# Attention on one core: the first score piece of a unit moved a unit earlier on TensorE, beside the last score piece of the unit before it; the second moved between the turned pieces

## The chip, the core and the metric

The kernel runs on one core of a Trainium2 chip. The metric is device microseconds of one execution; a figure with a spread is the median of several executions. Five engines of the core work from instruction streams of their own and meet at semaphores only: TensorE (PE in the rows; its weight loads are PEld), VectorE (DVE), ScalarE (ACT), GpSimd (POOL) and SyncE (SP), which issues the transfers.

## The reference, cut to what matters

Four graph layers follow each other on 4096 nodes with 128 features. The second is attention with 4 heads of 32 features, masked by an adjacency matrix:

```python
q = (x @ Wq + bq).reshape(n, H, C)
k = (x @ Wk + bk).reshape(n, H, C)
v = (x @ Wv + bv).reshape(n, H, C)
attn = jnp.einsum('nhc,mhc->hnm', q, k) / np.float32(np.sqrt(C))
mask = adj == 0.0
neg = jnp.where(mask[None], -jnp.inf, attn)
m = jnp.max(neg, axis=-1, keepdims=True)
...
e = jnp.where(mask[None], 0.0, jnp.exp(neg - jnp.where(all_inf, 0.0, m)))
denom = jnp.sum(e, axis=-1, keepdims=True)
alpha = e / jnp.where(denom == 0.0, 1.0, denom)
out = jnp.einsum('hnm,mhc->hnc', alpha, v)
```

The change touches this layer alone. The layer before it (`layer0`) and the two behind it (`late_layers`) stay as they are.

## The kernel before

The 4096 nodes are 32 blocks of 128 rows, and each block has 4 heads. One head of one block is a **unit**; the 128 units are numbered u = 4·block + head, and the units of a block are called here head 0, head 1, head 2 and head 3. A unit has 4096 columns, cut into four pieces of 1024. For one unit u the work is this; the short names are used from here on:

- **S0 to S3** (line 745, `score`): TensorE makes the scores of a piece with two matmuls of 512 columns. There are two score buffers of PSUM: S0 and S2 write the one, S1 and S3 the other.
- **M0 to M3** (line 882, `mask_part`): VectorE adds the mask, writes the piece to SBUF (`at_probs`) and takes the row maximum.
- **E0 and E1** (line 829, `exponentials`): ScalarE takes the exponential of half a unit (2048 columns) each.
- **T0 to T3** (line 752, `turn`): TensorE transposes a piece as eight blocks of 128x128 into one of two other PSUM buffers. T0 and T2 of a unit share one of them, T1 and T3 the other.
- **C0, C1, C2** (line 834, ScalarE) and **K** (line 892, VectorE): the turned pieces 0, 1, 2 and 3 are copied back to SBUF.
- **V** (line 763, `values`): TensorE multiplies the turned probabilities with the values, 32 matmuls on quarters of the array (64 rows of the trace). They write a corner of the buffer that T0 of this unit used, and the last quarter of them waits for K.
- **tiles** (line 842, `tiles_of`): ScalarE copies the result of V to SBUF. T1 of the next unit writes the buffer in which that result stood, so it waits for tiles (`tiles_out`).
- In a unit of head 0, TensorE also adds up the tiles of the block before (line 771, `add_tiles`) ahead of V; VectorE has some small steps for the block before in heads 0, 1 and 3, the longest in head 1 (line 937), and ScalarE one more small exponential (line 838) in head 2.

Each engine runs an order that is written out by hand in its `unit` function. Scores are made two units ahead (`LEAD`). While unit u is turned:

- TensorE: T0, S0 of u+2, T1, T2, S1 of u+2, T3, S2 of u+2, (add_tiles), V, S3 of u+2.
- VectorE: a transpose of a block of the adjacency matrix (line 900), M0 of u+2, the maximum of u+1 (line 888), M1 of u+2, K, M2 and M3 of u+2.
- ScalarE: C0, C1, C2, then E0 and E1 of u+1, then tiles.

The waits that hold these orders together are in `score` (a score buffer is free when the piece that used it last was masked: line 743, so S0 of a unit waits for M2 of the unit before), in `turn` (line 750, the exponentials) and in `unit` (`tiles_out`, and `wait_copied` ahead of T2, T3 and V: T2 waits for C0, T3 for C1, V for C2).

Of the kernel before, what the change touches and what calls it, by code (L numbers as in the profile page):

```python
# [16 lines left out]
HEADS = 4  # L17
# [537 lines left out]
def attention(nc, t, m, dram):  # L555


    UNITS = HEADS * NB
    LEAD = 2
    WIDE = 2 * CW  # L560
# [8 lines left out]
    with ExitStack() as ctx:  # L569
# [40 lines left out]
        def wait_copied(engine, u, p):  # L610

            if p in BY_DVE:
                engine.wait_ge(dve_copied, len(BY_DVE) * u + BY_DVE.index(p) + 1)
            else:
                engine.wait_ge(act_copied, len(BY_ACT) * u + BY_ACT.index(p) + 1)
# [121 lines left out]
        @block.tensor  # L737
        def _(pe):
            def score(u, h, i, p, first=False):
                if p == 0:  # L740
                    pe.wait_ge(q_loaded[h], 32 * i + 32)
                if not (first and p < 2):
                    pe.wait_ge(masked, PARTS * u + p - 1)
                for c in range(2):
                    last = pe.matmul(scores[p % 2][:, c * CW:(c + 1) * CW], q_in[:, h, :],  # L745
                                     m.k_stack[:, h, p * WIDE + c * CW:p * WIDE + (c + 1) * CW], start=True, stop=True)
                last.then_inc(scored, 1)

            def turn(u, h, p):
                pe.wait_ge(exp_ready, 2 * u + p // 2 + 1)  # L750
                for r in range(PAIR):
                    last = pe.transpose(pair_of(h, p)[:, r * P:(r + 1) * P],  # L752
                                        probs[:, h, p * WIDE + r * P:p * WIDE + (r + 1) * P], m.ident[:])
                last.then_inc(transposed, 1)

            def values(u, h):

                for g in range(G):
                    if g == G - 2:
                        wait_copied(pe, u, 3)  # L760
                    for r in range(GC):
                        part = slice((g * GC + r) * P, (g * GC + r + 1) * P)
                        last = pe.matmul(value_of(h)[r * HC:(r + 1) * HC, :], m.v[:, g * GC + r, h * HC:(h + 1) * HC],  # L763
                                         probs[:, h, part], start=(g == 0), stop=(g == G - 1))
                last.then_inc(tiled, 1)

            def add_tiles(i):

                pe.wait_ge(tiles_out, HEADS * i + HEADS)
                for h in range(HEADS):  # L770
                    last = pe.matmul(added_tiles[:, h * HC:(h + 1) * HC], tiles[:, h, :], m.ident_sum[:], start=True, stop=True)
                last.then_inc(summed, 1)

            def unit(i, h, first=False, last=False):

                u = i * HEADS + h
                scored_ahead = not (last and h >= HEADS - LEAD)

                def ahead(p):
                    if scored_ahead:  # L780
                        score(u + LEAD, (h + LEAD) % HEADS, i + (h + LEAD) // HEADS, p)


                turn(u, h, 0)
                ahead(0)
                if not (first and h == 0):
                    pe.wait_ge(tiles_out, u)
                if h == 1 and not first:
                    pe.wait_ge(out_ready, i)
                turn(u, h, 1)  # L790
                wait_copied(pe, u, 0)
                turn(u, h, 2)
                ahead(1)
                wait_copied(pe, u, 1)
                turn(u, h, 3)
                ahead(2)
                wait_copied(pe, u, 2)
                if h == 0 and not first:
                    add_tiles(i - 1)
                values(u, h)  # L800
                ahead(3)

            last_chunk.turn()
            last_chunk.project()
            pe.wait_ge(*last_chunk.k_stacked_but_one)
            score(0, 0, 0, 0, first=True)
            pe.wait_ge(*last_chunk.q_split)
            score(0, 0, 0, 1, first=True)
            score(0, 0, 0, 2)
            pe.wait_ge(*last_chunk.k_stacked)  # L810
            score(0, 0, 0, 3)
            for p in range(PARTS):
                score(1, 1, 0, p)
            pe.wait_ge(*last_chunk.vs_out)
            for h in range(HEADS):
                unit(0, h, first=True)
            with pe.Fori(1, NB - 1) as i:
                for h in range(HEADS):
                    unit(i, h)
            for h in range(HEADS):  # L820
                unit(NB - 1, h, last=True)
            add_tiles(NB - 1)
# [541 lines left out]
def graph_layers(nc, t, out, phases=(layer0, attention, late_layers)):  # L1364
    scratch = lambda name, shape: nc.dram_tensor(name, shape, F32, kind="Internal").ap()
    dram = Places()
    dram.adj_t, dram.out = scratch("adj_t", [N, N]), out
    dram.x1, dram.skip, dram.x2 = (scratch(name, [N, D]) for name in ("x1", "skip", "x2"))
    (dram.q_parts,) = (scratch(name, [HEADS, 2 * HC, N]) for name in ("q_parts",))
    with ExitStack() as ctx:  # L1370
        sb = lambda name, shape, dt=F32: ctx.enter_context(nc.sbuf_tensor(name, shape, dt))
        m = Places()
        m.ident, m.ident_sum = sb("ident", [P, P]), sb("ident_sum", [P, HC])
        m.w_io, m.w_gru, m.w_beta = sb("w_io", [D, 2 * D]), sb("w_gru", [D, 7, D]), sb("w_beta", [P, 3 * D])
        m.b_msg = sb("b_msg", [D, 1])
        m.b_ih, m.b_hh, m.b_rz = sb("b_ih", [D, 3]), sb("b_hh", [D, 3]), sb("b_rz", [D, 2])
        m.row_inv, m.col_inv = sb("row_inv", [P, NB]), sb("col_inv", [P, NB])
        m.passed = ctx.enter_context(nc.semaphore("passed"))
        with ExitStack() as attention_only:
            asb = lambda name, shape, dt=F32: attention_only.enter_context(nc.sbuf_tensor(name, shape, dt))  # L1380
            m.k_stack = asb("k_stack_sb", [P, HEADS, N], F32R)
            m.v = asb("v", [P, NB, D])


            m.kept = attention_only
            m.pairs = [attention_only.enter_context(nc.psum_tensor(f"pair{k}", [P, 2 * CW], F32)) for k in range(4)]
            m.block = attention_only.enter_context(nc.Block())
            m.last = Places()
            for phase in phases[:2]:
                phase(nc, t, m, dram)  # L1390
        for phase in phases[2:]:
            phase(nc, t, m, dram)
# [21 lines left out]
```

## Time and profile before

| | |
|---|---|
| median of 3 runs | 2030.04 us (2029.9 to 2030.46) |
| the profiled execution | 2027.83 us, with a span of 2026.0 us from the first to the last instruction |
| mean granted clock of TensorE | 0.983 of full speed |
| busy over the span | PE 94%, PEld 78%, DVE 84%, ACT 75%, POOL 28% |
| a round of four units, from 682.94 to 714.29 us | 31.35 us |

The profiled execution is 2.2 us below the median of the runs. The attention layer repeats its round of four units with the same spacing through the layer, so a round from its middle stands for all; the loop has 32 rounds, one for each block of rows.

### The profile page before, as it was taken

Reading aid. Unit: us, or ns where it says so; the run is one execution under the profiler, and the core shown is the slowest. Engines: PE = TensorE matmul, PEld = TensorE weight load, DVE = VectorE, ACT = ScalarE, POOL = GpSimd, SP = SyncE. Lnnn points to the kernel's source line nnn. Section 1 sums busy time; section 2 is a strip of 40 time slices with the busy share of each in tenths; the row PEclk is TensorE's granted clock in tenths of the full one; section 3 lists DMA queues with packets and bytes.
Section 4 is the critical chain, followed back from the end, with each engine's and each line's share of the span. In section 5 each row is a group of like instructions: output and inputs, shape, how many; then the busy total and the mean of one; then the engine's idle time right before and its main releaser. Section 6 shows DMA issues by size and latency. Waiting matters only on the chain. (4 is left out here: it accounts for less than half of the span.)

```text
span 2026.0 us, 53152 instructions
## 1 busy us (share of the span) xinstructions
PE 1896.8 (94%) x18359; PEld 1587.0 (78%) x18359; DVE 1694.8 (84%) x2627; ACT 1524.3 (75%) x2093; POOL 572.8 (28%) x310
## 2 busy tenths in 40 slices
PE   7999976999999999999999999957898989999998
PEld 7998964888888888888888888845666657888877
DVE  6565657999999999999999999958878778888887
ACT  6334225998999999999999899967767767777775
POOL 1000004554544545445455454222101010000000
PEclk9999987999999999999999999979999999999999
DMA  9999978777777777777777777456777779999996
GB/s 314 294 290 318 291 230 175 150 151 148 151 147 148 152 144 154 143 151 149 148 145 151 148 152 146 78 174 208 251 252 254 248 255 342 366 367 368 368 366 248
DMA packets 756421, 442.33 MB, mean 218 GB/s; under 512 B 551569, under 2 KB 602769, under 8 KB 756369
## 3 DMA queue, kind: packets, MB, share of 16 engines
q1 hardware_dynamic: 736512, 424.24, 76.7%
q10 hardware_dynamic: 19856, 17.45, 3.1%
q8 instruction: 26, 0.43, 0.1%
q14 instruction: 27, 0.21, 0.0%
HBM read 353.51 MB, written 79.69 MB: 214 GB/s over the span
## 5 line engine op out<-in xcount | busy, mean ns | idle before, releaser
L882 DVE CUSTOM_DVE_ANT_0 at_probs<-pair,at_mask 128x1024 f32<-128x1024 f32 x512 | 620.6, 1213 | 64.8 <-PE pair L745 59.5
L698 POOL TENSOR_SCALAR at_mask<-at_a_in 128x1024 bf16<-128x1024 f32 x124 | 450.0, 3629 | 574.9 <-DMA at_a_in<-adj_in 313.1
L1270 DVE TENSOR_TENSOR ll_a_low<-ll_a_in,ll_a_high 128x1024 fp32r<-128x1024 f32 x384 | 471.9, 1267 | 92.8 <-ACT ll_a_high L1205 78.9
L752 PE MATMUL pair<-ident,at_probs 128*128 128x128 f32 x4096 | 519.2, 274 | 1.4 <-ACT at_tiles L842 1.1
L752 PEld LDWEIGHTS pair<-ident,at_probs 128*128 128x128 f32 x4096 | 467.7, 140 | 65.9 <-ACT at_probs L834 2.2
L829 ACT ACTIVATE at_probs<-at_probs,at_neg 128x2048 f32<-128x2048 f32 x256 | 509.4, 1995 | 5.7 <-DVE at_neg L888 5.7
L1205 ACT ACTIVATE ll_a_high<-ll_a_in 128x1024 fp32r<-128x1024 f32 x384 | 395.9, 1055 | 91.5 <-PE ll_acc L1137 91.3
L834 ACT ACTIVATE at_probs<-pair 128x1024 f32<-128x1024 f32 x384 | 384.1, 1027 | 89.8 <-PE pair L752 89.0
L745 PE MATMUL pair<-k_stack_sb,at_q_in 128*128 128x512 f32 x1024 | 369.3, 442 | 19.6 <-DVE at_top L882 10.7
L1135 PE MATMUL ll_acc<-ll_a_high,ll_h_high 128*128 128x512 f32 x768 | 317.1, 413 | 38.0 <-DVE ll_a_low L1270 23.1
L1137 PE MATMUL ll_acc<-ll_a_high,ll_h_low 128*128 128x512 f32 x768 | 302.4, 394 | 0.0
L1136 PE MATMUL ll_acc<-ll_a_low,ll_h_high 128*128 128x512 f32 x768 | 302.3, 394 | 0.0
L763 PE MATMUL pair<-at_probs,v 128*32 128x128 f32 x8192 | 261.7, 276 | 5.2 <-DVE at_probs L892 5.2
L279 PE MATMUL pair<-l_h,l_a_in 128*128 128x129 f32 x2048 | 238.2, 277 | 22.5 <-DVE l_h L103 13.3
L279 PEld LDWEIGHTS pair<-l_h,l_a_in 128*128 128x128 f32 x2048 | 235.0, 193 | 29.3 <-issue 17.0
L763 PEld LDWEIGHTS pair<-at_probs,v 128*32 128x32 f32 x8192 | 210.8, 110 | 58.1 <-issue 34.7
L1135 PEld LDWEIGHTS ll_acc<-ll_a_high,ll_h_high 128*128 128x128 f32 x768 | 145.8, 190 | 93.8 <-DVE ll_a_low L1270 42.4
L745 PEld LDWEIGHTS pair<-k_stack_sb,at_q_in 128*128 128x128 f32 x1024 | 155.7, 192 | 48.8 <-issue 24.6
L1136 PEld LDWEIGHTS ll_acc<-ll_a_low,ll_h_high 128*128 128x128 f32 x768 | 146.2, 190 | 31.6 <-issue 3.8
L1137 PEld LDWEIGHTS ll_acc<-ll_a_high,ll_h_low 128*128 128x128 f32 x768 | 145.7, 190 | 31.8
L900 DVE STREAM_TRANSPOSE at_stage<-at_a_in 128x1024 f32<-128x1024 f32 x128 | 158.7, 1241 | 4.9 <-DMA adj_t<-at_stage 4.9
L892 DVE COPY at_probs<-pair 128x1024 f32<-128x1024 f32 x128 | 154.9, 1210 | 5.8 <-PE pair L752 5.8
(171 smaller groups left out, 1152.0 us busy)
## 6 DMA issues: line engine op xcount, KB each, us to landing
ll_a_in<-adj_t SPq DMA_DIRECT2D x256, 512.0 KB, 5.0
l_a_in<-adj_in SPq DMA_DIRECT2D x64, 1024.0 KB, 9.5
at_a_in<-adj_in SPq DMA_DIRECT2D x128, 512.0 KB, 4.5
adj_t<-at_stage SPq DMA_DIRECT2D x512, 128.0 KB, 2.8
ll_a_in<-adj_in SPq DMA_DIRECT2D x128, 512.0 KB, 6.4
at_q_in<-q_parts SPq DMA_DIRECT2D x256, 32.0 KB, 3.3
k_stack_sb<-l_high ACTq DMA_DIRECT2D x64, 64.0 KB, 2.9
k_stack_sb<-l_low ACTq DMA_DIRECT2D x56, 64.0 KB, 6.9
```

What stands on the lines that cost most here:

```text
L279: last = pe.matmul(block_of(k, b), a_in[:, g % RING, r, b * P:(b + 1) * P], h0[:, GR * g + r, :], start=(g == 0 and r == 0 and b % 2 == 0) ...
L698: pool.tensor_scalar(mask[:, k, c * SW:(c + 1) * SW], a_in[:, c * SW:(c + 1) * SW], 0.0, HIDE, ALU.is_equal, ALU.mult).then_inc(mask_ready, 1)
L745: last = pe.matmul(scores[p % 2][:, c * CW:(c + 1) * CW], q_in[:, h, :], m.k_stack[:, h, p * WIDE + c * CW:p * WIDE + (c + 1) * CW], start ...
L752: last = pe.transpose(pair_of(h, p)[:, r * P:(r + 1) * P], probs[:, h, p * WIDE + r * P:p * WIDE + (r + 1) * P], m.ident[:])
L763: last = pe.matmul(value_of(h)[r * HC:(r + 1) * HC, :], m.v[:, g * GC + r, h * HC:(h + 1) * HC], probs[:, h, part], start=(g == 0), stop=( ...
L829: act.activation(probs[:, h, c * HALF:(c + 1) * HALF], probs[:, h, c * HALF:(c + 1) * HALF], ACT.Exp, bias=neg[:, h:h + 1], accum_out=sums ...
L882: dve.tensor_tensor_reduce(out=probs[:, h, part], in0=scores[p % 2][:], in1=mask[:, k, part], scale=1.0, scalar=HIDE / 2, op0=ALU.add, op1 ...
L1135: pe.matmul(acc[k][:], high[:, j, :], upper, start=(j == 0), stop=False)
L1136: pe.matmul(acc[k][:], high[:, j, :], rest, start=False, stop=False)
L1137: last = pe.matmul(acc[k][:], low[:, j, :], upper, start=False, stop=(j == NB - 1))
L1205: act.activation(a_high[:, g % SPLITS], a_in[:, g % RING], ACT.Copy).then_inc(high_ready, 1)
L1270: dve.tensor_tensor(a_low[:, g % SPLITS], a_in[:, g % RING], a_high[:, g % SPLITS].bitcast(F32), ALU.subtract)\
```

## The change

On TensorE, S0 of a unit is issued a unit earlier: behind S3 of the unit before it, instead of between T0 and T1. S1 goes from behind T2 to behind T1. T0 and T1 of a unit then stand side by side, and so do T2 and T3, with the waits for C0 and C1 between S1, T2 and T3. Before the loop one more score piece (S0 of unit 2) is issued, and at the end the last three units issue no S0. The orders of the other engines are unchanged, and so is the number of instructions of each kind.

```diff
             def unit(i, h, first=False, last=False):
 
                 u = i * HEADS + h
-                scored_ahead = not (last and h >= HEADS - LEAD)
-
-                def ahead(p):
-                    if scored_ahead:
-                        score(u + LEAD, (h + LEAD) % HEADS, i + (h + LEAD) // HEADS, p)
+
+                def ahead(p, lead=LEAD):
+                    if not (last and h >= HEADS - lead):
+                        score(u + lead, (h + lead) % HEADS, i + (h + lead) // HEADS, p)
 
 
                 turn(u, h, 0)
-                ahead(0)
                 if not (first and h == 0):
                     pe.wait_ge(tiles_out, u)
                 if h == 1 and not first:
                     pe.wait_ge(out_ready, i)
                 turn(u, h, 1)
+                ahead(1)
                 wait_copied(pe, u, 0)
                 turn(u, h, 2)
-                ahead(1)
                 wait_copied(pe, u, 1)
                 turn(u, h, 3)
                 ahead(2)
...
                 values(u, h)
                 ahead(3)
+                ahead(0, LEAD + 1)
...
             for p in range(PARTS):
                 score(1, 1, 0, p)
+            score(2, 2, 0, 0)
             pe.wait_ge(*last_chunk.vs_out)
```

Two places of TensorE's stream in the loop over the blocks show what moved. In these rows `pair` is a PSUM buffer, `k_stack_sb` with `at_q_in` is a score matmul, `ident` with `at_probs` a transpose, and `v` with `at_probs` a matmul of V. The first place is a unit of head 2 before the change, from its T0 to its T2:

```order
L752 MATMUL pair<-ident,at_probs 128x128 [waits at_exp_ready]
L752 MATMUL pair<-ident,at_probs 128x128 x7
L741 ISA
L743 ISA [waits at_q_loaded0]
L745 MATMUL pair<-k_stack_sb,at_q_in 128x512 [waits at_masked]
L745 MATMUL pair<-k_stack_sb,at_q_in 128x512
L752 MATMUL pair<-ident,at_probs 128x128 [waits at_exp_ready,at_tiles_out]
L752 MATMUL pair<-ident,at_probs 128x128 x7
L615 ISA
L750 REGISTER_ALU [waits at_act_copied]
L752 MATMUL pair<-ident,at_probs 128x128 [waits at_exp_ready]
L752 MATMUL pair<-ident,at_probs 128x128 x7
```

The same unit after the change (lines are one higher), from its T0 to its T2:

```order
L753 MATMUL pair<-ident,at_probs 128x128 [waits at_exp_ready]
L753 MATMUL pair<-ident,at_probs 128x128 x7
L753 MATMUL pair<-ident,at_probs 128x128 [waits at_exp_ready,at_tiles_out]
L753 MATMUL pair<-ident,at_probs 128x128 x7
L746 MATMUL pair<-k_stack_sb,at_q_in 128x512 [waits at_masked]
L746 MATMUL pair<-k_stack_sb,at_q_in 128x512
L616 ISA
L751 REGISTER_ALU [waits at_act_copied]
L753 MATMUL pair<-ident,at_probs 128x128 [waits at_exp_ready]
L753 MATMUL pair<-ident,at_probs 128x128 x7
```

The score piece between T0 and T1 is gone, T1 with its wait for tiles stands directly behind T0, and S1 stands between T1 and T2. The second place is the end of V in a unit of head 1, and the start of the unit behind it, after the change:

```order
L764 MATMUL pair<-at_probs,v 32x128 [waits at_dve_copied]
L764 MATMUL pair<-at_probs,v 32x128 x7
L744 REGISTER_ALU
L746 MATMUL pair<-k_stack_sb,at_q_in 128x512 [waits at_masked]
L746 MATMUL pair<-k_stack_sb,at_q_in 128x512
L742 ISA
L744 ISA [waits at_q_loaded0]
L746 MATMUL pair<-k_stack_sb,at_q_in 128x512 [waits at_masked]
L746 MATMUL pair<-k_stack_sb,at_q_in 128x512
L751 ISA
L753 MATMUL pair<-ident,at_probs 128x128 [waits at_exp_ready]
```

Two score pieces now stand between the end of V and T0, each with a wait for VectorE; before the change there was one.

## Rows read from the trace of the kernel before

**Rows 1.** Busy time of each engine in attention; PEclk is the clock.

```profile
core 0: us, PE busy (x) PEld busy (x) DVE busy (x) ACT busy (x) POOL busy (x), PEclk, DMA share, GB/s
406.00:1290.00 884.00, 878.95 (x11964) 751.34 (x11963) 832.35 (x1494) 806.17 (x931) 454.18 (x224) 1.00 0.74 147
```

**Rows 2.** Timeline of PE, one round of units: start, length, work, idle before.

```profile
682.94 0.73 PE L745 MATMUL pair<-k_stack_sb,at_q_in 128*128 128x512 f32 x2
...
690.25 0.64 PE L763 MATMUL pair<-at_probs,v 128*32 128x128 f32 x16 [0.17 <-DVE at_probs L892]
690.83 0.73 PE L745 MATMUL pair<-k_stack_sb,at_q_in 128*128 128x512 f32 x2
691.39 1.04 PE L752 MATMUL pair<-ident,at_probs 128*128 128x128 f32 x8
...
692.74 1.97 PE L752 MATMUL pair<-ident,at_probs 128*128 128x128 f32 x16
...
696.44 1.99 PE L763 MATMUL pair<-at_probs,v 128*32 128x128 f32 x64
698.36 0.73 PE L745 MATMUL pair<-k_stack_sb,at_q_in 128*128 128x512 f32 x2
698.93 1.04 PE L752 MATMUL pair<-ident,at_probs 128*128 128x128 f32 x8
...
700.27 1.97 PE L752 MATMUL pair<-ident,at_probs 128*128 128x128 f32 x16
...
703.99 2.05 PE L763 MATMUL pair<-at_probs,v 128*32 128x128 f32 x64
705.96 0.73 PE L745 MATMUL pair<-k_stack_sb,at_q_in 128*128 128x512 f32 x2
706.54 1.03 PE L752 MATMUL pair<-ident,at_probs 128*128 128x128 f32 x8
...
707.88 1.98 PE L752 MATMUL pair<-ident,at_probs 128*128 128x128 f32 x16
...
712.40 1.95 PE L763 MATMUL pair<-at_probs,v 128*32 128x128 f32 x64
714.29 0.73 PE L745 MATMUL pair<-k_stack_sb,at_q_in 128*128 128x512 f32 x2
```

**Rows 3.** Timeline of DVE, the end of the unit of head 1 in that round.

```profile
688.98 1.22 DVE L892 COPY at_probs<-pair 128x1024 f32<-128x1024 f32 x1
690.11 1.22 DVE L882 CUSTOM_DVE_ANT_0 at_probs<-pair,at_mask 128x1024 f32<-128x1024 f32 x1
```

**Rows 4.** Line 752 on PE, 400 to 1290 us: duration in ns, min/median/max.

```profile
L752 PE MATMUL pair<-ident,at_probs x3638: 270/272/327, 401.2 to 1290.0; 128*128 128x128 f32 x192
```

**Rows 5.** Timeline of ACT, the same round.

```profile
691.75 0.26 ACT L842 ACTIVATE at_tiles<-pair 128x128 f32<-128x128 f32 x1
692.47 1.02 ACT L834 ACTIVATE at_probs<-pair 128x1024 f32<-128x1024 f32 x1 [0.46 <-PE pair L752]
693.81 1.97 ACT L834 ACTIVATE at_probs<-pair 128x1024 f32<-128x1024 f32 x2 [0.32 <-PE pair L752]
695.67 2.00 ACT L829 ACTIVATE at_probs<-at_probs,at_neg 128x2048 f32<-128x2048 f32 x1
...
699.73 0.26 ACT L842 ACTIVATE at_tiles<-pair 128x128 f32<-128x128 f32 x1
700.00 1.03 ACT L834 ACTIVATE at_probs<-pair 128x1024 f32<-128x1024 f32 x1
...
707.18 0.26 ACT L842 ACTIVATE at_tiles<-pair 128x128 f32<-128x128 f32 x1
...
714.79 0.26 ACT L842 ACTIVATE at_tiles<-pair 128x128 f32<-128x128 f32 x1
```

**Rows 6.** The page's costliest groups: the weight loads of the score matmuls.

```profile
L745 PEld LDWEIGHTS pair<-k_stack_sb,at_q_in 128*128 128x128 f32 x1024 | 155.7, 192 | 48.8 <-issue 24.6
```

**Rows 7.** Timeline of PE in the late layers: two 512-column matmuls in a row.

```profile
1700.49 0.39 PE L1137 MATMUL ll_acc<-ll_a_high,ll_h_low 128*128 128x512 f32 x1
1700.71 0.39 PE L1135 MATMUL ll_acc<-ll_a_high,ll_h_high 128*128 128x512 f32 x1
```

## The prediction

> **What bounds the kernel now.** I read the busy times of the attention stage first. PE counts as busy for 878.95 of 884 us, DVE for 832.35 and ACT for 806.17, at full clock [rows 1]. Such a share of PE does not tell whether it is late, since the lengths of matmuls overlap; the spacing of their starts does. So the second view is the timeline of PE over one round of four units, from S3 to S3 [rows 2]: head 1 takes 690.83 − 682.94 = 7.89 us, head 2 7.53, head 3 7.60 and head 0 8.33, in all 31.35.
>
> What decides each of them is read from V. Where V waits for nothing it lasts 1.95 us (the one at 712.40); it lasts 1.99 in head 2 and 2.05 in head 3, and in head 1 its last quarter starts at 690.25 [rows 2], 0.05 after K ended at 688.98 + 1.22 = 690.20 [rows 3]. So V waits for K of VectorE by a lot in head 1, by 0.10 in head 3, by 0.04 in head 2, and not in head 0. Behind V stand S3 and then M3, and M3 opens VectorE's next series up to K. This circle (M3, the series, K, last quarter of V, S3, M3) sets head 1 and, by a little, head 3 and 2; head 0 is set by PE's own work. **The change moves no member of that circle**, so none of these three heads can become shorter than the circle lets it, and head 0 not shorter than PE's work. What the change can do is make PE later than the circle.
>
> **Piece costs.** The last transpose of a piece lasts 0.27 [rows 4], so in the piece of 1.04 us the starts are (1.04 − 0.27)/7 = 0.11 apart and a T costs 8 × 0.11 = 0.88. From T0 to T1 with S0 between is 692.74 − 691.39 = 1.35 [rows 2], so a score piece costs 0.47. T1 with T2 lasts 1.97 where 0.27 + 15 × 0.11 = 1.92 would do: T2 is held 0.05 by its wait for C0 [rows 2].
>
> **What the move does to ScalarE.** The sum of PE's work stays: per unit the same four S, four T and one V. But S0 now stands ahead of T0, so T0 comes 0.47 later after S3. ScalarE's series hangs on T0: C0 starts at 692.47 [rows 5], 0.04 after T0 ends at 691.39 + 1.04 [rows 2]; E0 follows 3.20 after C0 (695.67), and 8.60 after T0's start tiles ends (699.73 + 0.26) in head 2; in head 3 it is 8.51 (707.18 + 0.26 − 698.93), without the small exponential [rows 2, 5]. Does the series get shorter, now that T1 follows T0 at once? ScalarE idles 0.32 ahead of C1 in the row at 693.81 [rows 5]. But C2 needs T2, and T2 needs the buffer that C0 empties: T2 starts at 692.74 + 1.97 − 1.04 = 693.67, 0.18 after C0's end at 693.49 and 2.28 after T0 [rows 2, 5]. In the new order PE could bring T2 at T0 + 0.88 + 0.88 + 0.47 = 2.23 at the earliest, so C0 still decides and C2, E0, E1 and tiles keep their distance to T0. The 0.32 only moves from ahead of C1 to ahead of C2.
>
> **What is late next: T1 behind tiles.** T1 stays 1.91 after S3 (700.27 − 698.36), since S0 goes from behind T0 to ahead of it. From T0 to the next S3 is 698.36 − 691.39 = 6.97 in head 2, without its 0.47 for S0 6.50. So T1 of head 3 would come 6.50 + 1.91 = 8.41 after T0 of head 2, and tiles ends at 8.60: T1 comes 0.19 too early, and waits. Behind it on PE stand S1, T2 and all that follows; ScalarE waits for them.
>
> The handover from ScalarE to a T is not in the trace for this wait, which never ends last before the change. Its bounds: 0.05 (K to V, rows 2 and 3) and 0.18 (C0 to T2). I take 0.15, because C0 to T2 has the same two engines and the same weight load, less a little for the register step that T2 has ahead of it and T1 has not.
>
> - **Head 3:** T1 waits 0.19 + 0.15 = 0.34. V's wait for K (0.10) and T2's hold (0.05) vanish in it: +0.19.
> - **Head 0:** T1 of head 3 is late, so T2 of head 3 comes 0.88 + 0.34 + 0.88 + 0.47 = 2.57 after T0 instead of 2.28, and tiles of head 3 at 8.51 + 0.29 = 8.80. T1 of head 0 would come at 705.96 − 698.93 = 7.03, less 0.10 (V's wait) and 0.47, plus 0.29, plus 1.92 (707.88 − 705.96), which is 8.67. It waits 0.13 + 0.15 = 0.28; T2's 0.05 vanishes: +0.23.
> - **Head 1:** tiles of head 0 ended at 714.79 + 0.26, 8.51 after T0 (706.54) [rows 2, 5]; with 0.23 more 8.74. From T0 to S3 at 714.29 is 7.75, less 0.47 plus 0.23, plus 1.9 to T1: 9.4. No wait, and K decides as before: 0.
> - **Head 2:** tiles of head 1 ended at 692.01 and T1 started at 692.74 [rows 2, 5]; 0.73 − 0.47 = 0.26 is left, more than the handover: no wait there. But S0 behind S3 has a wait of its own: M2 of the unit before. At the end of head 1 M2 ends at 690.11 + 1.22 = 691.33 [rows 3], and S0's place behind S3 is 0.56 after 690.83, where T0 stood: 691.39 [rows 2]. The wait itself is just over, but the weight load of 0.19 [rows 6], which hides in the matmul before it elsewhere, can start only then. Between 0 and 0.19; I take 0.09, of which V's wait of 0.04 for K takes its part: +0.05. In the other heads V ends later against K, and M2 is early enough.
>
> Together +0.47 of 31.35 us per round. The wait of head 0 exists from the second block on, so 31 rounds count: 31 × 0.47 = 14.6; I take **14 us**, since a first round or two run with other waits. On the profiled execution that is 2027.83 + 14 = 2041.8; it is 2.2 below the median, and on the median it is 2030.04 + 14 = **2044.0 us**. With the handover at 0.05 the three terms are +0.09, +0.13 and 0 to 0.05, some 0.25 a round or 8 us; at 0.18, and 0.19 for S0, they are +0.22, +0.26 and +0.15, 0.63 or 19 us.
>
> Nothing else has a price that I can find. The extra S0 ahead of the loop fills PE's time while it waits for VectorE there, and the query of a unit is loaded a round ahead.
>
> **The rivals.**
>
> *ScalarE catches up (no difference).* If C1 directly behind C0 did shorten the series by its 0.32, tiles would come at 8.28 after T0 in head 2 and 8.19 in head 3, against T1 at 8.41 and, without the carried delay, at 8.38: ahead by 0.13 to 0.19, about the handover. Then T2's 0.05 goes in two units and S0's 0.05 comes: −0.05 × 31 = −1.6 us, 2028.4. It decides if T2 can start before C0 has ended. For it speaks the idle time; against it the wait in the order and the 0.18 after C0 in the trace.
>
> *Two score pieces side by side stream faster (faster).* If S3 and S0 together cost one piece less than two, PE gains up to 0.47 a unit, T0 is not late, and no T1 waits. In heads 1 to 3 K would still decide; head 0, which only PE's work sets, would gain 0.47, or 31 × 0.47 = 14.6 us: 2015.5. It decides from a saving of about 0.3 on, where T1 no longer waits. Against it: 512-column matmuls in a row in the late layers start 0.22 to 0.23 apart (1700.49 to 1700.71) [rows 7], and two of them are the 0.47 a piece costs already. The Trainium skill (TensorE: Matmul & The Clock Gate, Back-to-back issue gap) gives 131 ns per matmul of 512 columns for a sustained stream of weight loads and matmuls; by that figure, as an estimate, four in a row would take 0.52 instead of 0.94 and the time would be near 2017. The trace here disagrees with it, with 0.22 to 0.23.
>
> *Both waits at their upper bound and more (over 2050).* If S0's load also stands open at the end of heads 2 and 3, every unit but one pays about 0.19 beyond the sum above: 31 × (0.63 + 0.1) = 23 us, 2053. Against it: where T1 has waited, V is late and M2 long done.
>
> **How the numbers follow.** A measurement of this kernel can tell about 0.2%, 4.1 us, from no change. The forecast's case (2034.2 to 2050) has 0.74, over 2050 0.07, no difference 0.11, faster 0.08. So slower 0.81, same 0.11, faster 0.08. The range reaches from the lower bound of the terms, with a little for the first rival's half way, to the upper: 2033 to 2050.
>
> **What would show it.** In the changed profile T1 of heads 3 and 0 starts 0.05 to 0.18 after tiles ends, and ScalarE has no idle time ahead of C1 and some 0.3 ahead of C2; head 1 still takes 7.89 and waits for K, while in head 3 V no longer does and VectorE idles longer ahead of M3. I am wrong if tiles ends before T1 needs it (then the rounds keep 31.35), if T0 of head 2 comes over 0.2 later than 1.04 after S3 (then S0's wait on M2 is the larger term), or if S3 and S0 take under 0.8 together.

## The result, and the profile after

The changed kernel takes 2046.52 us (median of 4 runs, 2044.27 to 2048.22) where the kernel before took 2030.15 beside it: a ratio of 1.0083, 95% interval 1.007 to 1.0095. The change makes the kernel slower by 16.4 us, 0.8%. The forecast was 2044.0, in a range of 2033 to 2050.

The profiled execution of the changed kernel has a span of 2046.4 us. In the same stretch of attention as [rows 1], less work gets done and the engines are less busy at the same clock; these are its busy times:

```profile
core 0: us, PE busy (x) PEld busy (x) DVE busy (x) ACT busy (x) POOL busy (x), PEclk, DMA share, GB/s
406.00:1290.00 884.00, 875.70 (x11759) 738.85 (x11758) 813.49 (x1470) 795.55 (x917) 449.63 (x221) 1.00 0.73 146
```

DVE falls from 832.35 to 813.49 us and ACT from 806.17 to 795.55, and 11759 matmuls are counted instead of 11964. All engines wait more. PE's busy share hardly shows it (875.70 against 878.95), as in [rows 1].

The timeline of PE over one round answers to [rows 2]; it starts with S3 and S0 at the end of head 1 (lines are one higher than before, and four matmuls of S3 and S0 now stand in one row):

```profile
698.08 1.31 PE L746 MATMUL pair<-k_stack_sb,at_q_in 128*128 128x512 f32 x4
699.23 1.91 PE L753 MATMUL pair<-ident,at_probs 128*128 128x128 f32 x16
...
701.45 1.96 PE L753 MATMUL pair<-ident,at_probs 128*128 128x128 f32 x16
...
705.70 1.20 PE L746 MATMUL pair<-k_stack_sb,at_q_in 128*128 128x512 f32 x4
706.73 2.23 PE L753 MATMUL pair<-ident,at_probs 128*128 128x128 f32 x16
...
709.27 1.91 PE L753 MATMUL pair<-ident,at_probs 128*128 128x128 f32 x16
...
711.58 1.95 PE L764 MATMUL pair<-at_probs,v 128*32 128x128 f32 x64
713.46 1.21 PE L746 MATMUL pair<-k_stack_sb,at_q_in 128*128 128x512 f32 x4
714.51 2.13 PE L753 MATMUL pair<-ident,at_probs 128*128 128x128 f32 x16
...
718.61 0.71 PE L746 MATMUL pair<-k_stack_sb,at_q_in 128*128 128x512 f32 x2
719.19 1.07 PE L772 MATMUL pair<-ident_sum,at_tiles 128*128 128x32 f32 x8
720.19 1.95 PE L764 MATMUL pair<-at_probs,v 128*32 128x128 f32 x64
722.08 1.19 PE L746 MATMUL pair<-k_stack_sb,at_q_in 128*128 128x512 f32 x4
...
729.39 0.64 PE L764 MATMUL pair<-at_probs,v 128*32 128x128 f32 x16 [0.18 <-DVE at_probs L893]
729.97 1.30 PE L746 MATMUL pair<-k_stack_sb,at_q_in 128*128 128x512 f32 x4
```

From S3 to S3, head 2 takes 705.70 − 698.08 = 7.62 us, head 3 7.76, head 0 8.62 and head 1 7.89: 31.89 together, 0.54 more than before. Thirty-one rounds make 16.7 us, about the change of the medians. (The two profiled executions are 20.4 us apart; the runs of the changed kernel themselves spread over 4 us.) Where no wait comes between, T0 and T1 take 1.91 together (699.23); in head 3 they take 2.23 and in head 0 2.13. So T1 waits 0.32 and 0.22, inside rows that count as busy.

What T1 waits for stands in the timeline of ACT, which answers to [rows 5]:

```profile
700.30 1.94 ACT L835 ACTIVATE at_probs<-pair 128x1024 f32<-128x1024 f32 x2 [0.57 <-PE pair L753]
702.58 1.02 ACT L835 ACTIVATE at_probs<-pair 128x1024 f32<-128x1024 f32 x1 [0.34 <-PE pair L753]
...
707.56 0.26 ACT L843 ACTIVATE at_tiles<-pair 128x128 f32<-128x128 f32 x1
707.81 1.03 ACT L835 ACTIVATE at_probs<-pair 128x1024 f32<-128x1024 f32 x1
709.00 1.03 ACT L835 ACTIVATE at_probs<-pair 128x1024 f32<-128x1024 f32 x1 [0.17 <-PE pair L753]
710.34 1.02 ACT L835 ACTIVATE at_probs<-pair 128x1024 f32<-128x1024 f32 x1 [0.31 <-PE pair L753]
...
718.01 1.03 ACT L835 ACTIVATE at_probs<-pair 128x1024 f32<-128x1024 f32 x1 [0.30 <-PE pair L753]
```

Tiles of head 2 end at 707.82. T1 of head 3 is the last 1.04 of the row that ends at 706.73 + 2.23 = 708.96; counted back from there it starts at 707.92, 0.10 after tiles. ScalarE still idles: in head 2, where T1 does not wait, C1 follows C0 at once (700.30) and 0.34 stands ahead of C2; in head 3 it is 0.17 ahead of C1 and 0.31 ahead of C2.

VectorE pays in idle time ahead of M3. Its waits for S3, in the timeline of DVE:

```profile
699.01 1.23 DVE L883 CUSTOM_DVE_ANT_0 at_probs<-pair,at_mask 128x1024 f32<-128x1024 f32 x1 [0.35 <-PE pair L746]
...
714.39 1.23 DVE L883 CUSTOM_DVE_ANT_0 at_probs<-pair,at_mask 128x1024 f32<-128x1024 f32 x1 [0.65 <-PE pair L746]
```

At the end of head 1 it is still 0.35; at the end of head 3 it is 0.65, so VectorE is no longer what head 3 waits for. The sum of PE's weight-load waits in this stretch names the releasers:

```profile
PEld pair L764 <- ACT at_probs L835: 30.7, 84, 0.4
...
PEld pair L746 <- issue: 16.7, 84, 0.2
PEld pair L753 <- ACT at_tiles L843: 16.6, 56, 0.3
...
PEld pair L746 <- DVE at_top L883: 12.9, 55, 0.3
```

The waits of T1 for tiles are new: 56, two in each round. So are 55 of a score piece for a mask, but half of these are a name alone. Some 0.20 of weight-load idle time stands ahead of S3 in every unit; three a round are put down to "issue" (84 times), and the fourth to a mask. The other half, one a round, is S0's wait for M2 at the end of head 1 (1.31 against 1.20 in the rows of PE). The first row, too, has to be read with care. V waits for C2 by this row, but S2 to V takes what it took where C2 had long been done (see the last section).

### The profile page after: what moved, and what is told of

It reads as the page before. It is cut to its first block and busy times, and to the rows that moved or that the text cites. A ratio compares the mean times of both kernels' runs of the same rounds, so it can differ in the third digit from the quotient of the medians.

```text
span 2046.4 us, 53182 instructions
## 1 busy us (share of the span) xinstructions
PE 1910.8 (93%) x18359; PEld 1588.2 (78%) x18359; DVE 1688.3 (83%) x2627; ACT 1526.7 (75%) x2093; POOL 573.0 (28%) x310
## 5 line engine op out<-in xcount | busy, mean ns | idle before, releaser
L753 PE MATMUL pair<-ident,at_probs 128*128 128x128 f32 x4096 | 507.8, 275 | 5.5 <-ACT at_tiles L843 1.5
L753 PEld LDWEIGHTS pair<-ident,at_probs 128*128 128x128 f32 x4096 | 457.1, 141 | 66.1 <-ACT at_tiles L843 20.5
L746 PE MATMUL pair<-k_stack_sb,at_q_in 128*128 128x512 f32 x1024 | 343.6, 437 | 18.7 <-DVE at_top L883 9.8
L764 PEld LDWEIGHTS pair<-at_probs,v 128*32 128x32 f32 x8192 | 215.1, 110 | 50.5 <-ACT at_probs L835 34.7
L746 PEld LDWEIGHTS pair<-k_stack_sb,at_q_in 128*128 128x128 f32 x1024 | 163.1, 192 | 65.7 <-DVE at_top L883 25.7
```

Of the source, the lines that this page charges most:

```text
L753: last = pe.transpose(pair_of(h, p)[:, r * P:(r + 1) * P], probs[:, h, p * WIDE + r * P:p * WIDE + (r + 1) * P], m.ident[:])
```

## The experiments

Two theories were held against each other. **Theory A** is the prediction's: ScalarE's series from C0 to tiles comes later against the next T1, because of where the two score pieces stand. **Theory B**: the cost lies in S0's place behind S3, with its new wait for M2. Each run stands beside runs of the kernel before on the same chip (2027.89 us median for the first four, 2028.49 for the last three).

**One part alone: S1 between T1 and T2, S0 as before.**

```diff
                 turn(u, h, 1)
+                ahead(1)
                 wait_copied(pe, u, 0)
                 turn(u, h, 2)
-                ahead(1)
```

> One part alone: S1 stands between T1 and T2 as in the changed kernel, S0 stays between T0 and T1 as before. Theory A (ScalarE's series up to tiles comes later against the next T1): T2 comes 0.4 us later after T0 (2.70 instead of 2.28), so C2 and tiles do too; T1 of heads 3 and 0 wait for tiles, some 0.2 us each, heads 1 and 2 keep 7.89 and 7.5. 2036 to 2044 us. Theory B (the cost is S0's place behind S3, with its wait for M2): nothing of that is in this kernel, 2028 to 2031 us.

2040.6 us, ratio 1.007 (1.0053 to 1.0087). Its timeline of PE over heads 2 and 3, from S3 to S3:

```profile
694.35 0.73 PE L745 MATMUL pair<-k_stack_sb,at_q_in 128*128 128x512 f32 x2
...
701.78 0.73 PE L745 MATMUL pair<-k_stack_sb,at_q_in 128*128 128x512 f32 x2
702.35 1.03 PE L752 MATMUL pair<-ident,at_probs 128*128 128x128 f32 x8
...
703.97 1.09 PE L752 MATMUL pair<-ident,at_probs 128*128 128x128 f32 x8
...
709.56 0.73 PE L745 MATMUL pair<-k_stack_sb,at_q_in 128*128 128x512 f32 x2
```

Head 3 takes 7.78. From T0 to T1, with S0 between them, it is 703.97 − 702.35 = 1.62, and 1.35 in [rows 2]: T1 waits 0.27, with S0 at its old place, and its row is 0.06 longer than that of T0. Theory B has no reason for that. Here it is T2 that comes later after T0, by the score piece ahead of it, and C2 and tiles with it. Head 2 falls to 701.78 − 694.35 = 7.43, where I had expected it to keep its 7.5; the section on why the prediction was right says why.

**The other part alone: S0 behind S3, S1 as before.** In the changed kernel:

```diff
                 turn(u, h, 1)
-                ahead(1)
                 wait_copied(pe, u, 0)
                 turn(u, h, 2)
+                ahead(1)
```

> The other part alone: S0 behind S3, a unit earlier, as in the changed kernel, S1 stays between T2 and T3 as before. T0, T1 and T2 then stand in a row. Theory A: T2 still waits for C0, 2.28 us after T0, but PE has only T1 to fill that time and loses some 0.5 us in every unit, in head 1 partly in place of V's wait for K; some 1.5 to 1.9 us a round more than before, 2077 to 2090 us. Theory B: the same as the changed kernel, 2044 to 2049 us.

2086.49 us, ratio 1.0292 (1.0275 to 1.0309). One unit of its timeline of PE:

```profile
709.08 1.30 PE L746 MATMUL pair<-k_stack_sb,at_q_in 128*128 128x512 f32 x4
710.21 1.91 PE L753 MATMUL pair<-ident,at_probs 128*128 128x128 f32 x16
712.44 1.09 PE L753 MATMUL pair<-ident,at_probs 128*128 128x128 f32 x8 [0.32 <-ACT at_probs L835]
...
717.18 1.30 PE L746 MATMUL pair<-k_stack_sb,at_q_in 128*128 128x512 f32 x4
```

T2 comes 2.23 after T0, and T0 and T1 cost 2 × 0.88 = 1.76: PE loses 0.47 us until C0 has emptied the buffer for T2 (0.32 of it show as idle time, the rest lies in the length of T1's row). This unit takes 8.10. So the two halves of the change are no independent pieces: S1's move fills the hole that S0's move tears, and the pair costs 16 us where S0's move alone costs 59.

**S0 two units ahead, but behind T1.** In the kernel before:

```diff
                 turn(u, h, 0)
-                ahead(0)
...
                 turn(u, h, 1)
+                ahead(0)
                 wait_copied(pe, u, 0)
```

> S0 of the unit two ahead stands behind T1 instead of ahead of it, everything else as before (S1 between T2 and T3); no S0 behind S3, no new wait for M2. Theory A: T0 is as early as before and tiles too, but T1 comes 0.47 us earlier, so T1 of head 3 waits some 0.3 us and T1 of head 0 some 0.1 to 0.2; heads 1 and 2 as before. 2036 to 2044 us. Theory B: 2028 to 2031 us.

2038.03 us, ratio 1.005 (1.0034 to 1.0067). T0 with T1 of heads 3 and 0 in its timeline of PE:

```profile
701.93 2.21 PE L752 MATMUL pair<-ident,at_probs 128*128 128x128 f32 x16
...
709.77 2.06 PE L752 MATMUL pair<-ident,at_probs 128*128 128x128 f32 x16
```

T1 waits 2.21 − 1.91 = 0.30 in head 3 and 0.15 in head 0, without any S0 behind S3 and with ScalarE's series at its old place. What counts is the distance between T1 and tiles, whichever of the two is moved.

**C2 cut to half.** In the changed kernel, so that the second half of the turned piece 2 is left out of the result:

```diff
-                act.activation(probs[:, h, p * WIDE:(p + 1) * WIDE], pair_of(h, p)[:], ACT.Copy).then_inc(act_copied, 1)
+                n = CW if p == 2 else WIDE
+                act.activation(probs[:, h, p * WIDE:p * WIDE + n], pair_of(h, p)[:, 0:n], ACT.Copy).then_inc(act_copied, 1)
```

> The changed kernel, with C2 copying 512 of its 1024 columns: the second half of the turned piece 2 is left out of the result. ScalarE's series from T2 to tiles is some 0.4 us shorter. Theory A: the waits of T1 for tiles in heads 3 and 0 and of add_tiles for C2 in head 0 vanish; what is left is S0's wait for M2 at the end of head 1, 0.07 us, and a little in head 0. 2031 to 2038 us. Theory B: ScalarE plays no part, 2044 to 2049 us.

2031.84 us, ratio 1.002 (1.0011 to 1.003). PE's order is that of the changed kernel, and three quarters of the loss are gone. Its timeline of PE over head 0:

```profile
706.57 1.30 PE L746 MATMUL pair<-k_stack_sb,at_q_in 128*128 128x512 f32 x4
707.70 1.91 PE L753 MATMUL pair<-ident,at_probs 128*128 128x128 f32 x16
...
711.65 0.71 PE L746 MATMUL pair<-k_stack_sb,at_q_in 128*128 128x512 f32 x2
712.20 0.97 PE L772 MATMUL pair<-ident_sum,at_tiles 128*128 128x32 f32 x8
713.11 1.95 PE L764 MATMUL pair<-at_probs,v 128*32 128x128 f32 x64
```

T1 no longer waits (1.91), and add_tiles follows S2 by 0.55 and V follows add_tiles by 0.91, where it is 0.58 and 1.00 in the changed kernel. What is left shows as the wait of S0 for M2: S3 and S0 take 1.30 here at the end of head 3, where V is no longer late.

**The control: the kernel before with the same cut.** The edit and what it leaves out are the same.

> A control: the kernel before, with C2 copying 512 of its 1024 columns, so that the second half of the turned piece 2 is left out of the result. Theory A: in the old order tiles are early enough for T1 in every head, so a shorter ScalarE series gains nothing; within 0.1% of before. If ScalarE's series was already a bound before the change, 0.3% or more faster.

2028.67 us, ratio 1.0002 (0.9993 to 1.0011). In the old order ScalarE's series bounds nothing.

**VectorE's long step of head 1 moved behind K, in the kernel before.** This tests the prediction's reading of what bounds the kernel.

```diff
-                    elif h == 1 and n in (1, 3):
-                        (logit, bound)[n // 2]()
+                    elif h == 1 and n in (3, 4):
+                        (bound, logit)[n - 3]()
...
                 copy_out(u, h, 3)
+                if h == 1:
+                    small(4)
                 ahead(2)
```

> The kernel before, with VectorE's longest small step of head 1 (0.55 us) moved from ahead of M1 to behind K. It tests the circle that sets head 1: M3, the series up to K, the last quarter of V, S3, M3. If that circle sets head 1, K comes some 0.47 us earlier there, head 1 falls from 7.89 to about 7.5 and head 2 grows by 0.1 to 0.2 because M2 and M3 come later: 0.15 to 0.3 us a round, 0.2 to 0.5% faster than before. If PE's own work sets head 1, nothing changes.

2020.32 us, ratio 0.9954 (0.9941 to 0.9968), the fastest kernel of this study. Its timeline of PE over heads 1 and 2:

```profile
711.98 0.73 PE L745 MATMUL pair<-k_stack_sb,at_q_in 128*128 128x512 f32 x2
...
717.61 1.99 PE L763 MATMUL pair<-at_probs,v 128*32 128x128 f32 x64
719.53 0.73 PE L745 MATMUL pair<-k_stack_sb,at_q_in 128*128 128x512 f32 x2
...
727.07 0.73 PE L745 MATMUL pair<-k_stack_sb,at_q_in 128*128 128x512 f32 x2
```

Head 1 takes 7.55 instead of 7.89, and V there hardly waits (1.99). Head 2 stays at 7.54; the 0.1 to 0.2 that I expected it to grow by did not come.

**The same step moved, in the changed kernel.**

> The changed kernel with the same step moved behind K. Theory A with its second term (S0 behind S3 waits for M2): M2 of head 1 comes 0.5 us later while V and S3 come earlier, so S0 waits about 0.5 us longer at the end of head 1; head 1 falls to about 7.5 and head 2 grows to about 8.1. The round stays where it was or grows by 0.1: 2044 to 2052 us, no part of the gain that the same move may have without the change. If S0's wait for M2 costs nothing, the gain is the same as without the change, 0.2 to 0.5%.

2044.25 us, ratio 1.0079 (1.0063 to 1.0094): no gain. Its timeline of PE at the end of head 1:

```profile
719.61 1.19 PE L746 MATMUL pair<-k_stack_sb,at_q_in 128*128 128x512 f32 x4
...
727.11 0.74 PE L746 MATMUL pair<-k_stack_sb,at_q_in 128*128 128x512 f32 x2
728.06 0.74 PE L746 MATMUL pair<-k_stack_sb,at_q_in 128*128 128x512 f32 x2 [0.22 <-DVE at_top L883]
728.64 1.91 PE L753 MATMUL pair<-ident,at_probs 128*128 128x128 f32 x16
```

Head 1 falls to 7.50, but S0 then comes 0.95 after S3, where S3 and S0 together otherwise need 1.2 to their very end, and T0 comes 1.53 after S3 instead of 1.03. So S0's wait for M2 is real, small in the changed kernel because VectorE's step happens to stand elsewhere, and it makes the changed order stiff: S3 and S0 side by side need M1 and M2 both done, which the old order had a T to spare for.

## Why the prediction was right

**The bound.** Head 1 kept its 7.89 in the changed kernel and V still waits for K there. Moving one step of VectorE out of the circle took 0.34 us from it; this is shown. For heads 2 and 3 the reading was wrong: "the change moves no member of that circle" does not hold there. VectorE's series has M1 in it, and M1 needs S1. In the kernel before, S1 stands behind T2, and in head 2 M1 starts 0.18 after its end (694.47 + 0.71 = 695.18) and 1.30 after M0:

```profile
694.06 1.18 DVE L882 CUSTOM_DVE_ANT_0 at_probs<-pair,at_mask 128x1024 f32<-128x1024 f32 x1
694.47 0.71 PE L745 MATMUL pair<-k_stack_sb,at_q_in 128*128 128x512 f32 x2
...
695.36 1.22 DVE L882 CUSTOM_DVE_ANT_0 at_probs<-pair,at_mask 128x1024 f32<-128x1024 f32 x1
```

In the changed kernel, with S1 ahead of T2, it is 1.19 (and in head 3 1.24 instead of 1.30):

```profile
701.32 1.19 DVE L883 CUSTOM_DVE_ANT_0 at_probs<-pair,at_mask 128x1024 f32<-128x1024 f32 x1
...
702.51 1.22 DVE L883 CUSTOM_DVE_ANT_0 at_probs<-pair,at_mask 128x1024 f32<-128x1024 f32 x1
```

So S1's move does shorten the series up to K, and moved alone it let head 2 fall to 7.43, below the 7.53 that the prediction took as the least. In the changed kernel PE is late in heads 2 and 3 for other reasons and V waits for K in neither (1.95 in both), so the sum lost nothing by this; that was luck, not reasoning. That head 2 did not grow when the long step was moved fits it too, since VectorE had this wait to give away, but no run tests that.

**T1 behind tiles.** This was the main term, and it is the main cause: the change and three runs move T1 and tiles against each other in four ways, and the wait appears or vanishes with their distance. The sizes: in head 3 T1 waits 0.32 (0.34 in the sum), V's wait for K and T2's hold go as foreseen (1.95 and 1.91 in the rows), and the head grows by 0.16 where +0.19 was in the sum. In head 0 T1 waits 0.22 instead of 0.28. The handover was taken as 0.15; counted the same way, it is 0.10.

**S0 behind S3.** At the end of head 1 the four matmuls take 1.31 instead of 1.20, so 0.11 where 0.09 was taken between 0 and 0.19; head 2 grows by 0.09 instead of 0.05.

**What the sum left out.** Head 0 grew by 0.29, not 0.23. Ahead of add_tiles stands the wait for C2, and C2, which is late with T2, ends at 718.01 + 1.03 = 719.04, just ahead of add_tiles at 719.19. From S2 to V it takes 1.58 there, and 1.46 with C2 cut to half: 0.12 that I had not priced. The 0.06 that T1 waited less takes half of it back, and the other half is what head 0 lies above the sum. The whole is 0.54 a round against 0.47 in the sum, 16.4 us against 14.

**The rivals.** ScalarE did not catch up. Where T1 does not wait, the idle time moved from ahead of C1 to ahead of C2 (0.34 in head 2), and T2 is held for C0 by 0.05 as before (T2 with T3 takes 1.96 at 701.45 and 1.91 at 709.27). Where T1 waits, the sign that I had named does not hold: 0.17 stands ahead of C1 in head 3, and T2 comes 0.43 after C0's end (707.81 + 1.03 = 708.84), so there it is PE's own order that makes T2 late. S0's move alone shows T2's wait for C0 open, 0.32 in a row. Two score pieces side by side do not stream faster: T0 comes 705.70 to 706.73, 1.03 after S3 without a wait, which is the 0.56 of one piece and the 0.47 of another. So the 131 ns per matmul that the Trainium skill (TensorE: Matmul & The Clock Gate, Back-to-back issue gap) gives for a sustained stream is not what these four matmuls show: the second pair costs 0.47, some 0.23 for each. The case over 2050 did not come; S0's wait shows at the end of head 1 alone, until ScalarE's waits are taken away (1.30 at the end of head 3 with C2 cut).

## What to carry to other kernels

A piece of work that stands between two waits of an in-order engine is a spacer: before moving it, list for each wait behind it what must have ended by then, and how much earlier that ends now; here the least slack between tiles and T1 was 0.28 us, in head 3, and the piece was 0.47. The two places must be judged together, since one half of the change filled the hole of the other. And where the stages of a loop are bound by different engines, look for the step that stands in the tightest circle: 0.55 us of VectorE's work, moved past one copy, made this kernel 0.5% faster, while a new order of the engine that looks busiest did not.

## What the runs showed that I had not expected

S2 to V takes about 0.64 us in heads 1, 2 and 3 of every kernel (695.80 is S2's start ahead of V at 696.44 in the kernel before, 704.01 and 704.65 with C2 cut), whether C2 ended 0.66 ahead of V (693.81 + 1.97 against 696.44, [rows 5]) or 0.22 (710.34 + 1.02 against 711.58 in the changed kernel), and the label of that idle time differs: 30.7 us over 84 waits are put down to ACT in the changed kernel, and with S0 behind T1 nearly the same amount to "issue":

```profile
PEld pair L763 <- issue: 29.9, 84, 0.4
```

So about 0.36 us of weight-load idle time at the start of V belongs to V itself, whose matmuls use a quarter of the array each; why, no run here tells. It stands in three of the four units of a round, in every kernel of this study; in head 0 add_tiles lies between.
